# The sum that makes dt, moved from VectorE to TensorE and ScalarE in a fused attention and state-space network

### What is the reference?

```python
x_dbl = jnp.einsum('bsd,ed->bse', u, x_proj_w)
dt_r, B, C = jnp.split(x_dbl, [DT_RANK, DT_RANK + N], axis=-1)
dt = jax.nn.softplus(jnp.einsum('bsr,dr->bsd', dt_r, dt_proj_w) + dt_proj_b)
A = -jnp.exp(A_log)

def step(h, inp):
    dt_t, B_t, C_t, u_t = inp
    dA = jnp.exp(dt_t[:, :, None] * A)
    h = h * dA + (dt_t * u_t)[:, :, None] * B_t[:, None, :]
    y = jnp.einsum('bdn,bn->bd', h, C_t)
    return (h, y)
```

### What does the change do?

For tiles 1 to 3 VectorE's addition is gone. TensorE adds the logarithm, through the identity, onto the relu that lies in the PSUM bank, and ScalarE copies the bank to dt. VectorE's product with u moves from behind scan 7 to behind scan 9, and TensorE's turning of it from step 9 to step 11. Tile 0 keeps the addition on VectorE.

```diff
@@ tensor_program
+        def sum_dt(m):
+            pe.wait_ge(relu_ready, m + 1)
+            pe.wait_ge(soft_step, 3 * m + 3)
+            pe.matmul(dt_bank(m), ident[:], soft[:], start=False, stop=True, skip_group_check=True).then_inc(dt_summed, 1)
...
                     if n == 1:
                         project_dt(m + 1)
-                    if n == 9:
+                    if n == 7:
+                        sum_dt(m + 1)
+                    if n == 11:
                         turn_dtu(m + 1)
@@ scalar_program
+        def copy_dt(m):
+            act.wait_ge(dt_summed, m)
+            act.activation(dt[m % 2][:], dt_bank(m), ACT.Copy).then_inc(dt_ready, 1)
...
                     if n in (5, 6, 8):
                         soften(m + 1, (5, 6, 8).index(n))
+                    if n == 10:
+                        copy_dt(m + 1)
                     if n == 14:
                         copy_dtu(m + 1)
@@ vector_program
                 scan(m, n)
-                if m + 1 < MT and n == 6:
-                    make_dt(m + 1)
-                if m + 1 < MT and n == 7:
+                if m + 1 < MT and n == 9:
                     make_dtu(dve, m + 1)
```

More of the change, by code:

```diff
@@ L1207, in mamba @@
     c_out, c_in = sem("c_out"), [sem(f"c_in{j}") for j in range(N // 2)]
-    dt_done, soft_step, relu_ready, dt_ready, dtu_ready = (
-        sem(n) for n in ("dt_done", "soft_step", "relu_ready", "dt_ready", "dtu_ready"))
+    dt_done, soft_step, relu_ready, dt_summed, dt_ready, dtu_ready = (
+        sem(n) for n in ("dt_done", "soft_step", "relu_ready", "dt_summed", "dt_ready", "dtu_ready"))
     dtu_turned, dtu_t_ready = sem("dtu_turned"), sem("dtu_t_ready")
```

### What did one profiled run look like?

How to read it: one execution, slowest core, us unless ns; L and a number is a source line. 1 busy time by engine, 2 the same in 40 slices (tenths; PEclk the granted TensorE clock), 3 DMA queues, 4 the chain that set the end, 5 groups by cost and what they waited for, 6 DMA issues and landing times.

```text
span 261.5 us, 5274 instructions; the slowest of 8 cores (257.8 to 261.5 us)
## 1 busy us (share of the span) xinstructions
PE 213.4 (82%) x1800; PEld 164.0 (63%) x1800; DVE 183.9 (70%) x316; ACT 134.2 (51%) x224; POOL 116.2 (44%) x122
## 2 busy tenths in 40 slices
PE   0399959886968898779979899848987898978984
PEld 0288746754646456658958753437866777867863
DVE  1369685478894026468786556459999999999962
ACT  2153622554215775355443347699749749756210
POOL 4480021240110001123120361299999999999940
PEclk9999968799997999999997999997999999999998
DMA  5999999200000000000000000497000000000002
GB/s 103 223 299 339 341 243 273 74 0 4 0 3 0 3 3 0 0 3 0 1 1 3 0 0 0 50 301 300 3 3 1 3 0 4 3 0 3 0 3 80
DMA packets 9145, 17.42 MB, mean 67 GB/s; under 512 B 1744, under 2 KB 3792, under 8 KB 9120
## 3 DMA queue, kind: packets, MB, share of 16 engines
q1 hardware_dynamic: 8448, 17.01, 22.5%
q10 hardware_dynamic: 672, 0.09, 0.2%
HBM read 16.54 MB, written 0.56 MB: 65 GB/s over the span
## 4 chain that ended last, share of the span: by engine, by line
PE 49%; DVE 18%; issue 12%; POOL 7%; ACT 6%; DMA 3%; DVEq 2%; SPq 0%; ACTq 0%; POOLq 0%
PE psum L369 9%; PE psum L495 6%; DVE store_linear L1615 6%; PE psum L1387 4%; PE psum L376 4%; POOL store_emb_w L1312 3%; PE psum L363 3%; PE psum L1371 3%; DMA x_rows<-given_x 3%; DVE store_scores L932 3%; PE psum L484 3%; PE psum L1420 3%; PE psum L1323 3%; ACT store_emb_w L695 2%; PE psum L457 2%
## 5 line engine op out<-in xcount | busy, mean ns | idle before, releaser
L1312 POOL TENSOR_TENSOR store_emb_w<-store_linear,store_scores 128x1024 f32<-128x1024 f32 x30 | 70.8, 2389 | 2.5 <-DVE store_linear L1615 2.3
L1615 DVE TENSOR_TENSOR_SCAN store_linear<-store_w,psum 128x512 f32<-128x512 f32 x40 | 45.9, 1199 | 3.7 <-ACT store_w L1564 3.7
L764 POOL TENSOR_TENSOR rstd<-mean_var,eps 128x2 f32<-128x2 f32 x14 | 2.8, 198 | 80.2 <-DVE mean_var L725 80.2
L1564 ACT ACTIVATE store_w<-store_emb_w,decay_rate 128x510 f32<-128x510 f32 x44 | 30.3, 714 | 8.1 <-DVE store_linear L1615 8.1
L1387 PE MATMUL psum<-ident,store_emb_w 128*128 128x128 f32 x240 | 32.3, 280 | 1.3 <-POOL store_emb_w L1312 1.3
L1387 PEld LDWEIGHTS psum<-ident,store_emb_w 128*128 128x128 f32 x240 | 26.9, 144 | 4.1 <-issue 1.9
L363 PE MATMUL psum<-ident,rows 128*128 128x128 f32 x56 | 11.6, 344 | 17.8 <-DVE rows L731 17.7
L1371 PE MATMUL psum<-store_w,store_emb_w 32*128 32x128 f32 (+1 forms) x384 | 19.6, 291 | 6.9 <-DVE store_linear L1615 5.9
L495 PE MATMUL psum<-store_scores 32*128 32x256 f32 x256 | 19.1, 412 | 5.7 <-DVE store_scores L932 2.3
L1371 PEld LDWEIGHTS psum<-store_w,store_emb_w 32*128 32x128 f32 (+1 forms) x384 | 16.7, 193 | 11.2 <-issue 10.9
L1615 DVE TENSOR_TENSOR_SCAN store_linear<-decay,psum 128x512 f32<-128x512 f32 x20 | 23.3, 1196 | 0.0
(11 more groups left out here) (182 smaller groups left out, 408.4 us busy)
## 6 DMA issues: line engine op xcount, KB each, us to landing
store_scores<-c_rows SPq DMA_DIRECT2D x8, 512.0 KB, 11.0
store_emb_w<-given_emb_w SPq DMA_DIRECT2D x3, 1024.0 KB, 15.3
store_emb_w<-given_emb_w SPq DMA_DIRECT2D x1, 1536.0 KB, 18.8
store_w<-given_w SPq DMA_DIRECT2D x2, 512.0 KB, 10.4
in_w<-given_in_proj SPq DMA_DIRECT2D x1, 1024.0 KB, 14.4
store_w<-given_w SPq DMA_DIRECT2D x1, 1024.0 KB, 10.0
row_vectors<-given_rows SPq DMA_DIRECT2D x2, 384.0 KB, 12.5
x_rows<-given_x SPq DMA_DIRECT2D x2, 256.0 KB, 5.4
```

Of the source, the lines that this page charges most:

```text
L1312: pool.tensor_tensor(seen[q % NS][:], state[q % NH][:], c_pair(q), ALU.mult)\
L1564: act.activation(by_element(decay[s % ND][:])[:, :, 1:T], by_element(dt[m % 2][:])[:, :, 1:T], ACT.Exp, scale=keep.decay_rate[:, m * N + S ...
L1615: dve.tensor_tensor_scan(state[s // 2 % NH][:, n % 2, :], decay[s % ND][:], inflow_view(s), 0.0, ALU.mult, ALU.add).then_inc(state_ready, 1)
```

### What were the times without the change?

| what | value |
|---|---|
| time, median of 3 runs | 278.0 us (277.13 to 280.3) |
| the profiled execution's own time | 263.04 us |
| its span, slowest core | 261.5 us (cores: 257.8 to 261.5) |
| busy PE / DVE / ACT / POOL | 213.4 / 183.9 / 134.2 / 116.2 us |
| the scan loop (L1615), first and last start | 172.8 and 244.7 us, 60 scans |
| GpSimd's products (L1312) | 30, 70.8 us busy, 2.5 us idle before them |

### What was expected?

VectorE was taken as the scan loop's limit, with GpSimd close behind. The terms +1.0 + 0.5 - 0.6 - 0.2 = +0.7 us gave 278.7 us, most likely between 277.0 and 281.0 (within 1%: 0.85).

### Did it help?

| what | before | changed |
|---|---|---|
| median, first comparison (7 runs each) | 277.83 us | 284.07 us |
| median, both again in a second comparison (8 and 4 runs) | 279.27 us | 282.98 us |
| scan loop, first scan to the end of the last whole scan | 73.1 to 73.2 us, all 8 cores | 77.2 to 77.3 us on five cores, 79.1 to 79.3 us on three |
| VectorE busy on the page | 183.9 us | 187.0 us |

A forecast was written before the change was run, and what follows sets the result against it.

The forecast's parts named there:

- every microsecond of VectorE's stream counts: Scan loop: VectorE is the limit, running almost without a pause; removing three additions frees at most 1.7 us, 0.6 per tile.
- The wait for dt in tile 0: VectorE, done with scan 9 by about 184.0, waits some 1.6 us for dt, ready near 185.7, before its product.
- scan 10 starts near 186.2 instead of 185.21: Tile 0: after the wait for dt and the product, scan 10 starts 1.0 us later.
- Tile 1: After step 6's adds dt is ready near 204.6; scan 10 starts near 205.3 against 204.8, 0.5 us later.
- Tile 2: TensorE has caught up, its rows in the loop having gaps, so 0.6 us is gained.
- The further 0.2 us that GpSimd was to absorb: Scan loop: GpSimd absorbs perhaps 0.2 us, entered in the sum as -0.2.
- TensorE's added matmuls fall into pauses: TensorE in the scan loop: its added 3 x 1.1 us falls mostly into pauses.
- The rival, all additions gained at 276.3 us: Freed scans release TensorE sooner, it reaches the sum earlier, all three additions gained: 276.3 us; no separate chance given.

### Why was the prediction wrong?

Measured were 284.07 us against 277.83 us in the first comparison, and 282.98 against 279.27 on one chip in the second, a ratio of 1.018 (1.010 to 1.026). The forecast was 278.7 us, between 277.0 and 281.0, most likely within 1% of the time before. The scan loop, 73.1 us before, takes 77.3 us on most cores and explains the loss. The main cause: the wait for dt pushed VectorE's product of dt and u into the middle of a GpSimd product, which held it up from 0.67 to 1.93 us; with a smaller hold-up in tile 2 that cost 1.9 us, and it brought with it a wait of 2.91 us for a late inflow in tile 1, where TensorE's clock also fell. Figures of the changed kernel are of core 4 and those of the kernel before of core 1, where no other is named; scans are counted from 0 through the tiles, 16 to a tile.

- **That every microsecond of VectorE's stream counts: right for what the additions took, wrong for what they give back.** Three additions of 0.58 us in its stream are gone. But VectorE then comes sooner to the inflow of scan 24 in tile 1, which TensorE makes no sooner: even with the sum ahead of the queued adds and the clock up, VectorE waited 1.2 us there, and the loop took 73.3 us, not less than the 73.1 before.
- **The wait for dt in tile 0: right.** TensorE's sum stands behind earlier adds, so VectorE was to wait about 1.6 us for dt; the trace has 1.57 us (1.5 to 1.6 on every core; 1.1 to 2.5 when the kernel was run again). With the sum moved ahead of those adds the wait was 0.7 us or less on seven cores and the kernel took 268.83 us against 268.42 before.
- **The failed step: "scan 10 starts near 186.2 instead of 185.21", 1.0 us later.** Counted from the first scan it started 2.3 us later (14.64 us instead of 12.37). The step took the product behind the wait for one of 0.67 us; it lasted 1.93 us in tile 0 and 1.32 us in tile 2, 1.9 us too much in all. The product reads two tiles in SBUF, as GpSimd's products do, and stands still until GpSimd's running product of 2.35 us has ended: that ends at 185.90 us, and VectorE's at 186.46, and wherever on the eight cores the two met, VectorE's ended 0.55 us after GpSimd's. In the kernel before it ran just where GpSimd had a gap, so no row showed the cost. That the operand does it is shown: with the product's dt read from PSUM instead, behind the same 1.57 us wait, it took 0.69 us and the loop 73.8 us on that core, 3.5 us less, of which 1.9 us are the product and 1.6 us a shorter wait in tile 1. The kernel's median came down by 1.9 us, from 282.98 to 281.11, so in the time only half of the loss is seen to come back; in the profiled execution of that kernel the part ahead of the loop, the same in both, took 2.3 us longer. The Trainium skill, SBUF — State Buffer, section "Who interferes with whom", says that a VectorE operation with two SBUF inputs and a GpSimd operation that reads SBUF shut each other out for a whole instruction; the 1.93 us beside 0.69 us agree.
- **Tile 1: a wrong wait.** A loss of 0.5 us was forecast there, as dt would be late; it was 1.8 us (2.91 us of a new wait, less the 0.58 us of the addition and 0.50 us that had been waited ahead of it). What VectorE met was the inflow of scan 24, for 2.91 us; dt was in time on most cores. VectorE came to that inflow earlier than before, as the addition that lay between is gone, and TensorE later, both from the delay of tile 0 and because its clock fell to 0.50 (1.2 GHz) on all eight cores. Where the clock stayed up in tile 1, on two cores of the repeated run, the wait was 1.2 to 1.4 us and the loop 75.9 and 76.4 us: the fall costs some 0.9 to 1.4 us. With the product read from PSUM it fell on none of eight cores, so the fall mostly comes with the delay. It isn't bound to the long product: it also came on one core in eight with the work added and nobody waiting, with the product alone moved, and with the sum ahead of the adds. On those three cores, too, TensorE's pause ahead of it began later (25.1 to 26.0 us after the first scan) than on the others of the same kernel (24.5 to 25.0).
- **Tile 2: a gain of 0.6 us was forecast.** There was no wait for dt, as forecast, but the product lasted 0.65 us longer and used the gain up. The further 0.2 us that GpSimd was to absorb had no row behind it, and no run shows it.
- **TensorE's added matmuls fall into pauses: right.** With the sums and copies all made, but nobody waiting for them, the loop took 73.1 to 73.4 us on seven cores and the kernel 1.005 times that before (1.001 to 1.009).
- **The rival, all additions gained at 276.3 us,** did not come: TensorE was no earlier at the sum than its backlog said, and began it 10.9 us after the first scan (forecast 183.8, which is 10.95 us after it).

Open is what decides whether the clock falls. Filling a pause of 1.5 us of TensorE in tile 0 left the fall on six of eight cores. The pause of 1.9 to 2.0 us just ahead of it is in the kernel before too, where the clock stayed at 1.00; there it begins 24.4 us after the first scan and ends at 26.3, here it ends at 28.7. With that pause filled in tile 0, the later one at the same place (26.8 us, 1.92 us long) went with a fall on one core and without on another, so its length and place in the loop don't decide alone.

### What carries over to other kernels?

Before an operation of VectorE with two SBUF inputs is moved, look at what GpSimd runs at its new place: its duration in the trace before holds only for the old one. Where one input also lies in PSUM, take it from there. And when work is handed round by way of two other engines, the price is the place in their queues: the same sum put ahead of the queued adds left the kernel at 1.002 times the time before (0.999 to 1.004). Before work is taken off the busiest engine, look at what it waits for next: the 1.74 us taken from VectorE here gained nothing in any run, in part because the next inflow came no sooner.

### What did the runs show of the hardware?

- VectorE's wait for GpSimd doesn't show as idle time or as a wait: it is counted within the instruction, 1.93 us instead of 0.69 us. In the list of VectorE's waits it is absent, and only the spread of durations of one line shows it (shortest, median and longest ns here):

```profile
L1256 DVE TENSOR_TENSOR store_emb_w<-store_emb_w,store_w_padded x4: 692/1006/1928, 167.3 to 226.5; 128x512 f32<-128x512 f32 x4
```

- The hold goes both ways. A GpSimd product that began 0.07 us after VectorE's lasted 2.87 us; with VectorE's dt read from PSUM, it lasted 2.38 us (the changed kernel, then that one, both core 4):

```profile
207.48 2.87 POOL L1312 TENSOR_TENSOR store_emb_w<-store_linear,store_scores 128x1024 f32<-128x1024 f32 x1 [2.09 <-DVE store_linear L1628]
```
```profile
219.04 2.38 POOL L1312 TENSOR_TENSOR store_emb_w<-store_linear,store_scores 128x1024 f32<-128x1024 f32 x1 [0.71 <-DVE store_linear L1633]
```

- A small shift multiplies: on three cores of the first profile the product of tile 1, too, met a GpSimd product and took 2.7 to 2.9 us, and their loops are 79.1 to 79.3 us instead of 77.3, with the same program.
- Around a pause of 1.9 to 2.0 us of TensorE in tile 1, with work of the same kind on both sides, the clock fell to half on all eight cores of the changed kernel, on six of eight when it was run again, and on none of eight of the kernel before or of the one that reads dt from PSUM. With the pause of 3.4 to 3.6 us early in tile 0 it fell on every core of every run.
